# One TensorE matmul per sequence in place of a VectorE operation: the skip term of a state-space block

## The chip, the cores and the metric

The kernel runs on one core of a Trainium2 chip. The metric is device time in microseconds (us). Engines: TensorE (PE for matmuls, PEld for the loads of their weights), VectorE (DVE), ScalarE (ACT), GpSimd (POOL) and SyncE (SP), which issues DMAs.

## The reference, cut to what matters

Eight sequences of 512 tokens with 128 channels pass through two blocks, each added to the residual with a gate. All is float32.

```
x  = x + ga * attn(layernorm(x) * (1 + ca) + sa)
x  = x + gb * ffn (layernorm(x) * (1 + cb) + sb)

attn(h):  xc, z = h @ W_in.T;  xs = silu(conv3(xc))
          dt = softplus(...xs...) + 1e-5;  B, C = projections of xs
          s_t = exp(-exp(A_log) dt_t) s_(t-1) + B_t dt_t xs_t      (16 states)
          y  = C * sum_over_states(s) + D_param * xs
          return (y @ W_out.T) * silu(z)
ffn(x):   one shared and two routed nets 128 -> 512 -> 128 with relu, summed
```

The term at stake is the skip `D_param * xs`. It is one number per channel times `xs`, and since the output projection is linear, `y @ W_out.T` can be formed as the projection of `C * ssum` plus the projection of `xs` with weights `D_param * W_out`.

## The kernel before, in words

Channels lie on the 128 partitions, so a sequence is a tile of 128 x 512. A start phase does the first normalisation, the input projections, the convolution and SiLU for all eight sequences and leaves `xs_all` and `zs_all` (8 x 512 columns each) in the chip's memory; GpSimd also forms `w_taps` there (L962) and the first `u_two` (L926).

After that the program is a software pipeline of stages i = 0 to 9, each with 16 steps s. The order of the instructions on each engine is written out by hand, and the engines wait for one another by semaphores. In stage i:

- the scan over sequence i runs: ScalarE makes a decay per state (L533, a ring of three PSUM banks), VectorE runs one scan per state (L816), VectorE (L803) and GpSimd (L917) make the scans' second inputs in pairs of states, and GpSimd adds the pairs of results up (L937) and folds the two halves (`sum_pair`, L943);
- sequence j = i - 1 is mixed. TensorE forms `C` in PSUM bank 7, called `misc` (`c_projection`, L364, at s = 2, after a wait for the step size that VectorE's `dt_sum`, L769, makes at s = 2 too). VectorE's `combine` (s = 4) multiplies `misc` by `s_sum` in place (L833) and then makes `y_sb = xs * D + misc` (L835). TensorE projects `y_sb` into `misc` (`out_projection`, L368, at s = 5). VectorE's `residual1` (s = 6) gates it (L840) and adds the residual (L847). TensorE centres that (`centre2`, L372, s = 7), ScalarE squares it (L592), TensorE averages (`variance2`, L380), ScalarE takes the logarithm and the exponential (L596, L600), VectorE normalises (L853, s = 10), ScalarE modulates (L608), and TensorE's `gate` (L385, s = 11) follows;
- the 12 expert tiles of a sequence follow its `gate`: five in the same stage (s = 11 to 15), seven in the next (s = 0 to 6). A tile is a `hidden` matmul (L400), a ReLU on ScalarE (L616) and an `output` matmul (L409). TensorE also makes the B row (`b_projection`, L349, s = 8) and the step size (`dt_projection`, L357, s = 13) of sequence i + 2.

The mixing of the last sequence and what is left of the experts is in the `last_steps` of TensorE and ScalarE, where `out_projection(7)` stands between expert tiles.

A matmul of 128 x 128 weights by 512 float32 columns shows as two records on PE and two on PEld. `w_out` is a part of `wsq_sb`, which a DMA loads at the start; the column of `D_param` is a part of `cols_sb`.

What sets the order around the change: VectorE runs `combine` after the scan of s = 4 and `residual1` after the scan of s = 6; TensorE runs `out_projection` ahead of the expert tile of s = 5, with a wait for `y_done`. GpSimd's next `sum_pair` waits for `cs_done`, which L833 sends.

Of the kernel before, what the change touches and what calls it, by code (L numbers as in the profile page):

```python
# [8 lines left out]
ALU = mybir.AluOpType  # L9
ACT = mybir.ActivationFunctionType  # L10

BATCH, T, D = 8, 512, 128
# [38 lines left out]
def adaln_kernel(nc, x, xT, cols, conv_rows, wsq, wmod, wlow, w1, w2, ident, b_dram, outT):  # L51
    ctx = ExitStack()
    with ctx:
        def sb(name, shape, dt=FP32):
            return ctx.enter_context(nc.sbuf_tensor(name, shape, dt))

        def sem(name):
            return ctx.enter_context(nc.semaphore(name))
# [12 lines left out]
        mean_mat = sb("mean_mat", [128, 128])  # L71
        gate_diff = sb("gate_diff", [128, 1])
        gate_rep = sb("gate_rep", [128, 128])
        m_dt = sb("m_dt", [128, D])
        m_c = sb("m_c", [128, D])
        a_pos = sb("a_pos", [128, STATES])
# [10 lines left out]
        def col(name, i=0, n=1):  # L87
            return cols_sb[:, COLS[name][0] + i:COLS[name][0] + i + n]

        w_xc, w_z, w_out = (wsq_sb[:, k * D:(k + 1) * D] for k in range(3))  # L90
# [5 lines left out]
        xs_all = sb("xs_all", [128, BATCH * T])  # L96
# [22 lines left out]
        s_sum = sb("s_sum", [128, T])  # L119
        y_sb = sb("y_sb", [128, T])  # L120
# [14 lines left out]
        net_out, misc = bank[:, 6, :], bank[:, 7, :]  # L135

        ld_cols, ld_wsq, ld_wmod, ld_wlow = sem("ld_cols"), sem("ld_wsq"), sem("ld_wmod"), sem("ld_wlow")
        ld_w1, ld_w2, ld_ident, ld_xT = sem("ld_w1"), sem("ld_w2"), sem("ld_ident"), sem("ld_xT")
        ld_conv, taps_set = sem("ld_conv"), sem("taps_set")
        ld_x = [sem(f"ld_x_{n}") for n in range(len(X_LOADS))]  # L140
        cen_set, consts_set, gate_sub, gate_set = sem("cen_set"), sem("consts_set"), sem("gate_sub"), sem("gate_set")
        cond_done, mod_mm, mod_step, mod_done = sem("cond_done"), sem("mod_mm"), sem("mod_step"), sem("mod_done")
        low_mm, low_done, a_exp_done, a_ready = sem("low_mm"), sem("low_done"), sem("a_exp_done"), sem("a_ready")

# [8 lines left out]
        u_done, u_copied, decay_done, scan_done = sem("u_done"), sem("u_copied"), sem("decay_done"), sem("scan_done")  # L153
        bu_dve, bu_pool, added, sum_done = sem("bu_dve"), sem("bu_pool"), sem("added"), sem("sum_done")
        last_added = sem("last_added")
        c_mm, cs_done, y_done, o_mm = sem("c_mm"), sem("cs_done"), sem("y_done"), sem("o_mm")
        attn_done, x2_done, cen2_mm, sq2_done = sem("attn_done"), sem("x2_done"), sem("cen2_mm"), sem("sq2_done")
        var2_mm, ln2_done, rstd2_done = sem("var2_mm"), sem("ln2_done"), sem("rstd2_done")
        xn2_done, h2_done, gate_mm = sem("xn2_done"), sem("h2_done"), sem("gate_mm")
# [6 lines left out]
        def seq(tile, b):  # L166
            return tile[:, b * T:(b + 1) * T]
# [15 lines left out]
        def wait_bu_slot(eng, i, g):  # L183

            before = GROUPS * i + g - BU_RING
            if before >= 0:
                eng.wait_ge(scan_done, PAIR * before + PAIR)
# [58 lines left out]
        def _(pe):  # L246
# [89 lines left out]
            pe.wait_ge(ld_w2, 16)  # L336
            pe.wait_ge(gate_set, 1)
            pe.wait_ge(cen_set, 2)
            pe.wait_ge(conv_done, 2 * (BATCH - PE_TAPS))
            pe.wait_ge(xs_done, BATCH)  # L340
            pe.wait_ge(zs_done, BATCH)
# [23 lines left out]

            def out_projection(j):
                pe.wait_ge(y_done, j + 1)
                nc.tensor.matmul(misc, w_out, y_sb[:], start=True, stop=True).then_inc(o_mm, 1)  # L368

            def centre2(j):  # L370
                pe.wait_ge(x2_done, j + 1)
# [64 lines left out]
            for i in range(BATCH):  # L436
                j, f = i - 1, i - 2
# [244 lines left out]
        def _(dve):  # L682
# [147 lines left out]
            def combine(j):  # L830
                dve.wait_ge(c_mm, j + 1)
                dve.wait_ge(sum_done, j + 1)
                nc.vector.tensor_tensor(misc, misc, s_sum[:], ALU.mult).then_inc(cs_done, 1)  # L833
                dve.wait_ge(cs_done, j + 1)
                nc.vector.scalar_tensor_tensor(y_sb[:], seq(xs_all, j), col("d"), misc,  # L835
                                               ALU.mult, ALU.add).then_inc(y_done, 1)

            def residual1(j):
                dve.wait_ge(o_mm, j + 1)
# [33 lines left out]
            for i in range(BATCH + 2):  # L873
                j, f = i - 1, i - 2
# [30 lines left out]
        @block.gpsimd  # L905
        def _(pool):
            def first_rstd(n):
                first, end = X_LOADS[n]
                g = slice(CHUNKS * first, CHUNKS * end)
                pool.wait_ge(moments_done, 3 * n + 3)  # L910
                nc.gpsimd.tensor_tensor(a_rstd[:, g], a_var[:, g], half_neg[:, g], ALU.pow).then_inc(rstd_done, 1)  # L911

            def multiply(i, g):
                pool.wait_ge(u_done, i + 1)
                pool.wait_ge(b_loaded[g], 16 * (i + 1))
                wait_bu_slot(pool, i, g)
                nc.gpsimd.tensor_tensor(bu_ring[:, (GROUPS * i + g) % BU_RING], b_rep[:, g],  # L917
                                        u_two[:, i % 2].unsqueeze(1).to_broadcast([128, PAIR, T]),
                                        ALU.mult).then_inc(bu_pool, 1)

            def make_u(p):
                pool.wait_ge(dt_done, p + 1)
                if p >= 2:
                    pool.wait_ge(u_copied, p - 1)
                    pool.wait_ge(bu_pool, len(POOL_GROUPS) * (p - 1))
                nc.gpsimd.tensor_tensor(u_two[:, p % 2], dt_ring[:, p % DT_RING], seq(xs_all, p), ALU.mult).then_inc(u_done, 1)  # L926

            def add(i, g):
                pool.wait_ge(scan_done, STATES * i + PAIR * g + PAIR)
                if g == 1:  # L930
                    if i > 0:
                        pool.wait_ge(sum_done, i)
                    first = s_ring[:, (GROUPS * i) % S_RING]
                else:
                    pool.wait_ge(added, ADDS * i + g - 1)
                    first = s_acc[:]
                nc.gpsimd.tensor_tensor(s_acc[:], first, s_ring[:, (GROUPS * i + g) % S_RING], ALU.add).then_inc(added, 1)  # L937

            def sum_pair(i):
                pool.wait_ge(added, ADDS * i + ADDS)  # L940
                if i > 0:
                    pool.wait_ge(cs_done, i)
                nc.gpsimd.tensor_tensor(s_sum[:], s_acc[:, 0], s_acc[:, 1], ALU.add).then_inc(sum_done, 1)  # L943

            def residual2(f):
                pool.wait_ge(net_scaled, f + 1)
                if f > 0:
                    pool.wait_ge(stored, 16 * f)
                nc.gpsimd.tensor_tensor(out_sb[:], net_sb[:], x2_two[:, f % 2], ALU.add).then_inc(out_done, 1)  # L949

            def mask_second(j):
                pool.wait_ge(first_done, j + 1)
                if j > 0:
                    pool.wait_ge(hid_mm, TILES * j)
                nc.gpsimd.tensor_tensor(h2[:, 2], h2[:, 0], h2[:, 1], ALU.subtract).then_inc(second_done, 1)

            pool.wait_ge(consts_set, 3)

            def taps():
                pool.wait_ge(ld_conv, 16)  # L960
                pool.wait_ge(ld_wsq, 16)
                nc.gpsimd.tensor_tensor(w_taps[:], conv_rep[:], w_xc.unsqueeze(1).to_broadcast([128, TAPS, D]),  # L962
                                        ALU.mult).then_inc(taps_set, 1)

            def first_u():
                pool.wait_ge(xs_done, 1)
                make_u(0)

            first_rstd(0)
            taps()  # L970
            first_rstd(1)
            first_rstd(2)
            first_rstd(3)
            first_rstd(4)
            first_u()
            multiply(0, 0)
            for i in range(BATCH + 1):
                j, f = i - 1, i - 2
                scanning = i < BATCH
                for s in range(STATES):  # L980
                    if s == 0 and scanning and i > 0:
                        add(i - 1, GROUPS - 1)
                        sum_pair(i - 1)
                    if scanning and s == 1:
                        multiply(i, 3)
                    if s == (9 if i == 0 else 3) and i + 1 < BATCH:
                        make_u(i + 1)
                    if scanning and s in (4, 6, 8, 10, 12, 14):
                        add(i, s // 2 - 1)
                    if scanning and s == 7:  # L990
                        multiply(i, 6)
                    if 0 <= f < LAST and s == 9:
                        residual2(f)
                    if i + 1 < BATCH and s == 11:
                        multiply(i + 1, 0)
                    if 0 <= j < LAST and s == 14:
                        mask_second(j)
# [42 lines left out]
```

## Time and profile before

| what | value |
|---|---|
| median of 3 runs | 342.75 us (341.14 to 343.56) |
| the profiled execution, its own time | 342.79 us |
| its span | 341.0 us |
| around the span | 1.79 us |
| mean granted clock of TensorE over the span | 0.91 |

The span is the stretch from the first to the last instruction on the engines. A profile page gives the busy time of each engine, 40 slices of the span, the chain of work that ended last, and groups of instructions by line of the code. A timeline gives single instructions: start, duration, engine, line, what is written and read, and in brackets how long the engine sat idle before and who ended that. The granted clock is 1.00 for 2.4 GHz and 0.50 for 1.2 GHz.

### The profile page before, as it was taken

Reading aid. Unit: us, or ns where it says so; the run is one execution under the profiler, and the core shown is the slowest. Engines: PE = TensorE matmul, PEld = TensorE weight load, DVE = VectorE, ACT = ScalarE, POOL = GpSimd, SP = SyncE. Lnnn points to the kernel's source line nnn. Section 1 sums busy time; section 2 is a strip of 40 time slices with the busy share of each in tenths; the row PEclk is TensorE's granted clock in tenths of the full one; section 3 lists DMA queues with packets and bytes.
Section 4 is the critical chain, followed back from the end, with each engine's and each line's share of the span. In section 5 each row is a group of like instructions: output and inputs, shape, how many; then the busy total and the mean of one; then the engine's idle time right before and its main releaser. Section 6 shows DMA issues by size and latency. Waiting matters only on the chain.

```text
span 341.0 us, 2632 instructions
## 1 busy us (share of the span) xinstructions
PE 271.2 (80%) x592; PEld 109.7 (32%) x592; DVE 259.8 (76%) x348; ACT 216.2 (63%) x347; POOL 228.2 (67%) x118
## 2 busy tenths in 40 slices
PE   3799933004799969996999699699959995999995
PEld 3344400001144414432442244144414441443441
DVE  5594579999968998999899889978996998712000
ACT  1057996573558577858876886768676656534442
POOL 1412606999997799979979997998799877400100
PEclk9999995555569999999999999979987998999999
DMA  8946606744523326515441653154233000000000
GB/s 215 374 208 242 254 3 253 247 140 162 173 83 122 125 58 233 174 65 165 177 154 31 219 185 126 65 215 150 96 78 141 0 0 32 0 0 0 33 0 31
DMA packets 16048, 42.87 MB, mean 126 GB/s; under 512 B 1632, under 2 KB 6112, under 8 KB 15904
## 3 DMA queue, kind: packets, MB, share of 16 engines
q1 hardware_dynamic: 15744, 42.28, 36.5%
q10 hardware_dynamic: 288, 0.42, 0.4%
q8 instruction: 5, 0.08, 0.1%
q14 instruction: 11, 0.09, 0.1%
HBM read 40.34 MB, written 2.36 MB: 125 GB/s over the span
## 4 chain that ended last, share of the span: by engine, by line
PE 58%; ACT 18%; DVE 10%; issue 8%; POOL 2%; DMA 2%; SPq 1%; DVEq 0%; ACTq 0%; POOLq 0%
PE bank L400 22%; PE bank L409 20%; DVE s_ring L816 4%; PE bank L385 3%; PE bank L364 3%; ACT bank L533 2%; POOL s_acc L937 2%; ACT g_ring L616 2%; DMA wsq_sb<-in_wsq 2%; ACT h L608 2%; PE bank L372 2%; PE bank L368 2%; DVE bu_ring L803 2%; ACT net_sb L623 2%; DVE x_norm L853 1%
## 5 line engine op out<-in xcount | busy, mean ns | idle before, releaser
L816 DVE TENSOR_TENSOR_SCAN s_ring<-bank,bu_ring 128x512 f32<-128x512 f32 x128 | 152.2, 1213 | 19.0 <-ACT bank L533 18.5
L937 POOL TENSOR_TENSOR s_acc<-s_acc,s_ring 128x1024 f32<-128x1024 f32 x47 | 110.6, 2353 | 19.1 <-DVE s_ring L816 17.7
L616 ACT ACTIVATE g_ring<-bank,cols_sb 128x512 f32<-128x512 f32 x96 | 66.0, 688 | 67.2 <-PE bank L400 67.1
L400 PE MATMUL bank<-h,w_sb 128*128 128x512 f32 x192 | 102.9, 627 | 0.0
L409 PE MATMUL bank<-g_ring,w_sb 128*128 128x512 f32 x192 | 99.2, 602 | 0.0
L533 ACT ACTIVATE bank<-dt_ring,a_neg 128x512 f32<-128x512 f32 x128 | 87.4, 688 | 14.2 <-DVE s_ring L816 13.8
L917 POOL TENSOR_TENSOR bu_ring<-b_rep,u_two 128x1024 f32<-128x1024 f32 x24 | 56.6, 2360 | 0.1
L400 PEld LDWEIGHTS bank<-h,w_sb 128*128 128x128 f32 x192 | 38.7, 201 | 50.1 <-issue 48.9
L409 PEld LDWEIGHTS bank<-g_ring,w_sb 128*128 128x128 f32 x192 | 35.8, 193 | 51.5 <-issue 42.1
L803 DVE TENSOR_TENSOR bu_ring<-b_rep,bank 128x1024 f32<-128x1024 f32 x40 | 48.0, 1199 | 0.0
L937 POOL TENSOR_TENSOR s_acc<-s_ring 128x1024 f32<-128x1024 f32 x8 | 18.9, 2360 | 13.9 <-DVE s_ring L816 13.9
L949 POOL TENSOR_TENSOR out_sb<-net_sb,x_two 128x512 f32<-128x512 f32 x7 | 8.9, 1269 | 27.7 <-ACT net_sb L623 27.7
L385 PE MATMUL bank<-h,gate_rep 128*128 128x512 f32 x16 | 11.7, 822 | 19.4 <-ACT h L608 19.4
L364 PE MATMUL bank<-xs_all,m_c 128*128 128x512 f32 x16 | 9.7, 693 | 18.3 <-DVE dt_ring L769 18.3
L871 DVE TENSOR_TENSOR out_sb<-net_sb,x_two 128x512 f32<-128x512 f32 x1 | 0.7, 693 | 23.0 <-ACT net_sb L623 23.0
L911 POOL TENSOR_TENSOR a_rstd<-a_var,half_neg 128x8 f32<-128x8 f32 (+1 forms) x5 | 7.0, 1397 | 14.7 <-DVE a_var L715 14.7
L926 POOL TENSOR_TENSOR u_two<-dt_ring,xs_all 128x512 f32<-128x512 f32 x8 | 10.2, 1274 | 9.4 <-DVE dt_ring L769 9.4
L380 PE MATMUL bank<-sq,mean_mat 128*128 128x512 f32 x16 | 9.8, 700 | 4.8 <-ACT sq L592 4.8
L592 ACT ACTIVATE sq<-bank 128x512 f32<-128x512 f32 x8 | 4.8, 597 | 12.9 <-PE bank L372 12.9
L349 PE MATMUL bank<-xs_all,wsq_sb 128*16 128x512 f32 x14 | 8.4, 682 | 5.7 <-ACT b_sb L500 3.5
L357 PE MATMUL bank<-xs_all,m_dt 128*128 128x512 f32 x14 | 8.3, 678 | 4.7 <-DVE dt_ring L769 4.7
L474 ACT ACTIVATE zs_all<-bank,mod 128x512 f32<-128x512 f32 x8 | 6.1, 776 | 9.3 <-DVE b_gb L753 6.0
(97 smaller groups left out, 255.7 us busy)
## 6 DMA issues: line engine op xcount, KB each, us to landing
b_rep<-b_dram SPq DMA_DIRECT2D x64, 512.0 KB, 4.6
x_res<-in_xT SPq DMA_DIRECT2D x1, 2048.0 KB, 11.6
outT<-out_sb SPq DMA_DIRECT2D x8, 256.0 KB, 2.1
s_ring<-in_x SPq DMA_DIRECT2D x3, 512.0 KB, 8.0
w_sb<-in_w SPq DMA_DIRECT2D x2, 768.0 KB, 7.2
s_ring<-in_x SPq DMA_DIRECT2D x2, 256.0 KB, 4.0
wmod_sb<-in_wmod ACTq DMA_DIRECT2D x1, 384.0 KB, 3.8
b_dram<-b_sb SPq DMA_DIRECT2D x8, 32.0 KB, 3.9
```

The source lines that it names most:

```text
L364: nc.tensor.matmul(misc, m_c[:], seq(xs_all, j), start=True, stop=True).then_inc(c_mm, 1)
L380: nc.tensor.matmul(var_bank(j), mean_mat[:], sq2[:], start=True, stop=True).then_inc(var2_mm, 1)
L385: nc.tensor.matmul(misc, gate_rep[:], h2[:, 0], start=True, stop=True).then_inc(gate_mm, 1)
L400: nc.tensor.matmul(hidden_bank(n), w1_sb[:, e, m * 128:(m + 1) * 128], h2[:, e], start=True, stop=True).then_inc(hid_mm, 1)
L409: nc.tensor.matmul(net_out, w2_sb[:, e, m], g_ring[:, n % G_RING], start=(t == 0), stop=(t == TILES - 1)).then_inc(net_mm, 1)
L533: nc.scalar.activation(bank[:, q % A_RING, :], dt_ring[:, i % DT_RING], ACT.Exp, scale=a_neg[:, n:n + 1]).then_inc(decay_done, 1)
L616: nc.scalar.activation(g_ring[:, n % G_RING], hidden_bank(n), ACT.Relu, bias=col("b1", t)).then_inc(hid_done, 1)
L803: nc.vector.tensor_tensor(bu_ring[:, (GROUPS * i + g) % BU_RING], b_rep[:, g], u_ps.unsqueeze(1).to_broadcast([128, PAIR, T]), ALU.mult).t ...
L816: nc.vector.tensor_tensor_scan(s_ring[:, group % S_RING, n % PAIR], bank[:, q % A_RING, :], bu_ring[:, group % BU_RING, n % PAIR], 0.0, AL ...
L917: nc.gpsimd.tensor_tensor(bu_ring[:, (GROUPS * i + g) % BU_RING], b_rep[:, g], u_two[:, i % 2].unsqueeze(1).to_broadcast([128, PAIR, T]), ...
L926: nc.gpsimd.tensor_tensor(u_two[:, p % 2], dt_ring[:, p % DT_RING], seq(xs_all, p), ALU.mult).then_inc(u_done, 1)
L937: nc.gpsimd.tensor_tensor(s_acc[:], first, s_ring[:, (GROUPS * i + g) % S_RING], ALU.add).then_inc(added, 1)
```

## The change

The skip leaves VectorE. GpSimd makes `w_skip = w_out * D` once, between its first `u_two` and its first product for the scans. `out_projection` becomes two matmuls into the same bank that add up: `w_skip` by `xs`, then `w_out` by `y_sb`, both behind the wait for `y_done`. `combine` is one multiplication that writes `y_sb`. The semaphore `cs_done` goes, and `sum_pair` waits for `y_done` in its place.

```diff
+        w_skip = sb("w_skip", [128, D])
...
+            pe.wait_ge(skip_set, 1)
             pe.wait_ge(conv_done, 2 * (BATCH - PE_TAPS))
...
             def out_projection(j):
                 pe.wait_ge(y_done, j + 1)
-                nc.tensor.matmul(misc, w_out, y_sb[:], start=True, stop=True).then_inc(o_mm, 1)
+                nc.tensor.matmul(misc, w_skip[:], seq(xs_all, j), start=True, stop=False)
+                nc.tensor.matmul(misc, w_out, y_sb[:], start=False, stop=True).then_inc(o_mm, 1)
...
             def combine(j):
                 dve.wait_ge(c_mm, j + 1)
                 dve.wait_ge(sum_done, j + 1)
-                nc.vector.tensor_tensor(misc, misc, s_sum[:], ALU.mult).then_inc(cs_done, 1)
-                dve.wait_ge(cs_done, j + 1)
-                nc.vector.scalar_tensor_tensor(y_sb[:], seq(xs_all, j), col("d"), misc,
-                                               ALU.mult, ALU.add).then_inc(y_done, 1)
+                nc.vector.tensor_tensor(y_sb[:], misc, s_sum[:], ALU.mult).then_inc(y_done, 1)
...
             def sum_pair(i):
                 pool.wait_ge(added, ADDS * i + ADDS)
                 if i > 0:
-                    pool.wait_ge(cs_done, i)
+                    pool.wait_ge(y_done, i)
...
+            def skip_weights():
+
+                pool.wait_ge(ld_wsq, 16)
+                pool.wait_ge(ld_cols, 16)
+                nc.gpsimd.tensor_tensor(w_skip[:], w_out, col("d").to_broadcast([128, D]), ALU.mult).then_inc(skip_set, 1)
...
             first_u()
+            skip_weights()
             multiply(0, 0)
```

## Rows read from the trace of the kernel before

**Rows 1.** The page: busy time of each engine over the span.
```profile
PE 271.2 (80%) x592; PEld 109.7 (32%) x592; DVE 259.8 (76%) x348; ACT 216.2 (63%) x347; POOL 228.2 (67%) x118
```
**Rows 2.** The page: the chain that ended last, by engine.
```profile
PE 58%; ACT 18%; DVE 10%; issue 8%; POOL 2%; DMA 2%; SPq 1%; DVEq 0%; ACTq 0%; POOLq 0%
```
**Rows 3.** Windows from gate to gate (gates of i = 2 to 7), columns in the first line.
```profile
core 0: us, PE busy (x) PEld busy (x) DVE busy (x) ACT busy (x) POOL busy (x), PEclk, DMA share, GB/s
...
127.53:158.88 31.35, 27.94 (x62) 11.07 (x62) 28.84 (x29) 23.72 (x40) 28.25 (x15) 1.00 0.45 145
...
190.23:221.58 31.35, 27.94 (x62) 11.06 (x63) 28.83 (x29) 23.72 (x40) 28.22 (x15) 1.00 0.43 143
221.58:254.37 32.79, 28.44 (x61) 11.58 (x61) 28.91 (x29) 23.81 (x40) 28.25 (x15) 0.93 0.40 133
254.37:286.95 32.58, 28.38 (x58) 11.78 (x59) 28.14 (x28) 21.37 (x35) 26.67 (x13) 0.91 0.16 53
```
**Rows 4.** Timeline of stage i = 4, from `dt_sum` to `centre2`.
```profile
171.71 0.67 DVE L769 SCALAR_TENSOR_TENSOR dt_ring<-dt_log,bank 128x512 f32<-128x512 f32 x1
...
172.43 1.13 PE L364 MATMUL bank<-xs_all,m_c 128*128 128x512 f32 x2 [0.15 <-DVE dt_ring L769]
...
174.69 0.67 DVE L833 TENSOR_TENSOR bank<-bank,s_sum 128x512 f32<-128x512 f32 x1
...
175.40 0.75 DVE L835 SCALAR_TENSOR_TENSOR y_sb<-xs_all,cols_sb,bank 128x512 f32<-128x512 f32 x1
...
176.06 1.21 DVE L803 TENSOR_TENSOR bu_ring<-b_rep,bank 128x1024 f32<-128x1024 f32 x1
...
177.19 2.33 DVE L816 TENSOR_TENSOR_SCAN s_ring<-bank,bu_ring 128x512 f32<-128x512 f32 x2
...
178.54 1.02 PE L368 MATMUL bank<-y_sb,wsq_sb 128*128 128x512 f32 x2
...
179.40 1.02 PE L400 MATMUL bank<-h,w_sb 128*128 128x512 f32 x2
179.60 0.76 DVE L840 SCALAR_TENSOR_TENSOR bank<-bank,mod,zs_all 128x512 f32<-128x512 f32 x1
...
180.39 0.69 DVE L847 TENSOR_TENSOR x_two<-bank,x_res 128x512 f32<-128x512 f32 x1
...
183.88 1.02 PE L372 MATMUL bank<-x_two,cen 128*128 128x512 f32 x2
```
**Rows 5.** The chain in order of time: start, length, what; the gate of that stage.
```profile
190.23 1.12 PE bank L385 x2
```
**Rows 6.** Windows over the idle stretch of TensorE ahead of a gate (columns as in rows 3).
```profile
156.35:158.85 2.50, 0.00 (x0) 0.00 (x0) 2.00 (x3) 2.29 (x5) 2.50 (x2) 1.00 0.80 198
...
219.05:221.55 2.50, 0.00 (x0) 0.00 (x0) 2.00 (x3) 2.29 (x5) 2.50 (x2) 1.00 0.62 218
250.90:254.30 3.40, 0.00 (x0) 0.00 (x0) 2.75 (x3) 3.19 (x7) 3.40 (x3) 0.83 0.51 118
```
**Rows 7.** Timeline of stage i = 1, around `combine` and `residual1`.
```profile
78.94 0.70 DVE L833 TENSOR_TENSOR bank<-bank,s_sum 128x512 f32<-128x512 f32 x1
...
80.34 1.22 DVE L803 TENSOR_TENSOR bu_ring<-b_rep,bank 128x1024 f32<-128x1024 f32 x1
...
80.48 2.08 PE L368 MATMUL bank<-y_sb,wsq_sb 128*128 128x512 f32 x2 [1.58 <-DVE y_sb L835]
...
83.72 0.74 DVE L840 SCALAR_TENSOR_TENSOR bank<-bank,mod,zs_all 128x512 f32<-128x512 f32 x1
```
**Rows 8.** Timeline: two `hidden` matmuls (four records) at the clock of 0.50.
```profile
95.27 3.62 PE L400 MATMUL bank<-h,w_sb 128*128 128x512 f32 x4
```
**Rows 9.** Timeline of the last mixing.
```profile
301.69 1.02 PE L368 MATMUL bank<-y_sb,wsq_sb 128*128 128x512 f32 x2
302.55 1.02 PE L400 MATMUL bank<-h,w_sb 128*128 128x512 f32 x2
302.75 0.76 DVE L840 SCALAR_TENSOR_TENSOR bank<-bank,mod,zs_all 128x512 f32<-128x512 f32 x1 [4.53 <-PE bank L368]
```
**Rows 10.** GpSimd at the start: the group of `w_taps`, then the timeline to its first sum.
```profile
L962 POOL TENSOR_TENSOR w_taps<-conv_rep,wsq_sb 128x384 f32<-128x384 f32 x1 | 1.0, 997 | 4.3 <-DMA wsq_sb<-in_wsq 4.3
...
35.40 4.69 POOL L917 TENSOR_TENSOR bu_ring<-b_rep,u_two 128x1024 f32<-128x1024 f32 x2
...
47.53 2.34 DVE L816 TENSOR_TENSOR_SCAN s_ring<-bank,bu_ring 128x512 f32<-128x512 f32 x2 [2.30 <-ACT bank L533]
...
53.31 2.36 POOL L937 TENSOR_TENSOR s_acc<-s_ring 128x1024 f32<-128x1024 f32 x1 [13.22 <-DVE s_ring L816]
```

More of the change, by code:

```diff
@@ L140, in adaln_kernel @@
         ld_x = [sem(f"ld_x_{n}") for n in range(len(X_LOADS))]
-        cen_set, consts_set, gate_sub, gate_set = sem("cen_set"), sem("consts_set"), sem("gate_sub"), sem("gate_set")
+        cen_set, skip_set, consts_set, gate_sub, gate_set = sem("cen_set"), sem("skip_set"), sem("consts_set"), sem("gate_sub"), sem("gate_set")
         cond_done, mod_mm, mod_step, mod_done = sem("cond_done"), sem("mod_mm"), sem("mod_step"), sem("mod_done")
@@ L155, in adaln_kernel @@
         last_added = sem("last_added")
-        c_mm, cs_done, y_done, o_mm = sem("c_mm"), sem("cs_done"), sem("y_done"), sem("o_mm")
+        c_mm,  y_done, o_mm = sem("c_mm"), sem("y_done"), sem("o_mm")
         attn_done, x2_done, cen2_mm, sq2_done = sem("attn_done"), sem("x2_done"), sem("cen2_mm"), sem("sq2_done")
```

## The prediction

> **What bounds the kernel now.** I began with the page. By busy share TensorE (80%) and VectorE (76%) stand nearly level, GpSimd behind them [rows 1]; that alone can't say which of the two the change will touch, since it takes from one and gives to the other. The chain that ended last lies on PE for 58% and on VectorE for 10% [rows 2]. So I cut the span from gate to gate. The period is 31.35 us three times in a row (the gates at 127.53, 158.88 and 190.23 open such stretches), and in each VectorE is busy 28.84, GpSimd 28.25, TensorE 27.94 [rows 3]. All three are close; the order of the waits decides.
>
> The timeline of one stage gives that order. TensorE starts `c_projection` at 172.43 after only 0.15 us of idleness and has no further wait noted down to `centre2` at 183.88; the wait for `y_sb` isn't one, since L835 ends at 176.15 and L368 starts at 178.54, 2.39 us later [rows 4]. From `centre2`'s start to the gate at 190.23 [rows 5] run 6.35 us of a serial chain (square, average, logarithm, exponential, normalise, modulate), in which TensorE stands still for 2.50 us [rows 6]. So the loop of a stage is: TensorE's own queue from gate to `centre2`, then the normalisation. VectorE is nearly a second bound: its scans before `residual1` end at 177.19 + 2.33 = 179.52, and L368's records end at 178.54 + 1.02 = 179.56; L840 starts at 179.60 [rows 4]. The two arrive together, so the later of them will decide after the change.
>
> **The change part by part.**
>
> *Taken from VectorE.* L833 starts at 174.69 and L803 at 176.06, 1.37 us for the two operations. One operation with L833's duration of 0.67 is left, so 0.70 us a stage go [rows 4]. That `y_sb` now lies in SBUF and not in PSUM I cost at nothing: L847, which also reads PSUM and writes SBUF, takes 0.69 [rows 4], so at most 0.02 comes back.
>
> *Added to TensorE.* One matmul a stage in two records. A matmul in a filled queue moves the next one by 179.40 - 178.54 = 0.86 us [rows 4]; that is the term. From below it could cost nothing if it went into idle time, but it stands behind the wait for `y_done`, together with the projection that it precedes, in a stretch where TensorE has no gap. From above it costs a matmul at the lower clock, where two take 3.62 us, hence some 1.7 with the last one's overhang taken off [rows 8]. I take 0.86.
>
> The Trainium skill, "TensorE: Matmul & The Clock Gate", section "Back-to-back issue gap", puts an isolated bf16 matmul of N columns at N / 2.4 + 2.5 ns, which is 0.22 us for 512. Read as a price without regard to type, seven added matmuls would by it come to an estimated 1.5 us. The spacing of 0.86 us for these float32 matmuls [rows 4] disagrees with that reading, and the row is what I use.
>
> *Per stage, in the steady part.* VectorE reaches `residual1` 0.70 earlier, at 178.82; the second matmul ends 0.86 later, at 180.42. VectorE waits 1.6 us where it waited 0.04, `residual1` moves later by 0.86, and VectorE's saving is spent on waiting. Behind it nothing takes the shift back. `centre2` follows from TensorE's queue, which is later by 0.86; x2 was ready at 181.08, 2.80 us ahead of it, and keeps that distance [rows 4]. The normalisation follows `centre2`. VectorE's scans from `residual1` on, and through them the decays, GpSimd's sums and `dt_sum`, stand to `o_mm` as they did, so the 0.15 of waiting at L364 stays. GpSimd gets its sums' inputs before `residual1` a bit earlier, and it is busy 28.25 of what will be 32.21. So the period grows by the full 0.86.
>
> *How often.* This holds from `c_projection` to `centre2` in the stages i = 2 to 7, six times. The seventh is the last mixing: L840 there waits 4.53 us for L368, and L400 follows 0.86 later, a full queue again [rows 9]; what follows is TensorE's to the end. Seven times 0.86 is +6.0 us.
>
> *Stage i = 1* has no expert tiles, and TensorE waits there for `y_sb` for 1.58 us, at the lower clock: L368 takes 2.08 [rows 7]. `y_sb` will be ready at 78.94 + 0.70 = 79.64 instead of 80.43. The pair takes 2.08 + 1.7 = 3.8 us, so it ends near 83.5. VectorE arrives 0.70 earlier than 83.72, at 83.0 [rows 7]. The later one, 83.5, decides: -0.2 us. The bounds are -0.7 (VectorE alone decides) and +0.9 (the pair starts no earlier).
>
> *Start.* GpSimd gets one operation of 128 x 128. `w_taps`, with three times the columns, took 0.997 us, and from the group's 0.997 down to nothing is the range; near 0.4 seems right by size. It moves the two products that start at 35.40 by as much. What hides it: the first scan starts at 47.53 by a wait for a decay, the products were done at 40.09, and GpSimd then sits idle for 13.22 us [rows 10]. Cost nothing; if that cover were gone, 0.4 once. `skip_set` is reached long before TensorE's first `out_projection`. `y_done` for `cs_done` in `sum_pair` is the end of the same multiplication: nothing.
>
> *The clock.* The three periods of 31.35 have a granted clock of 1.00. The next has 0.93 and lasts 32.79, though the idle stretch of TensorE ahead of it, 2.50 us, is the same as ahead of the 158.88 gate [rows 3, 6]. So a fall of the clock from 2.4 to 1.2 GHz costs a stage 32.79 - 31.35 = 1.44 us, and the length of the gap alone doesn't decide whether it comes. The stage after it, with a gap of 3.40, has the lower clock inside the gap [rows 6] and 0.91 over its period [rows 3]. Of the four short gaps (before the gates of i = 2, 3, 4 and 5) one brought a fall. The added matmul leaves the gaps as long as they are and moves each stage by another 0.86 against wherever the falls come. Bounds: one fall fewer, -1.4, and three more, +4.3. As the rows give no reason for one gap in four rather than any other share, I take an even chance for each of the four, two falls, one more than in the profile: +1.4 us. This is the least certain term.
>
> **Sum.** 6.0 - 0.2 + 0 + 1.4 = +7.2 us. Against the profiled execution's own 342.79 us (span 341.0 and 1.79 around it, which stay) this gives 350.0 us. The median of the runs shown is 342.75, so nothing is to be added for that. Without the clock's term it would be 348.6.
>
> **The rivals.**
>
> *VectorE is the bound and gets its time back.* For it: 28.84 of 31.35 busy, and it reaches `residual1` within 0.04 us of TensorE. Against it: its arrival must not be later than `o_mm` for anything to be lost, and a chain on PE for 58%. The saving would be 8 x 0.70 = 5.6 us: 337.2 us. It decides only if TensorE's added 0.86 found an empty place before `residual1`. Chance 0.03.
>
> *The matmul is taken up.* TensorE has 3.4 us of idleness a stage, and the normalisation could absorb the shift if something other than `centre2` held it (a decay waiting for scans on ScalarE, say). Against it: that idleness lies after `centre2`, and L840 is tied to `o_mm` on one side and `centre2` to the queue on the other. Time then: 342.8 - 0.2 = 342.6 us. Chance 0.05.
>
> *The added matmul is cheap.* The matmul of float32 shows as two records, 0.43 us apart; if an accumulating pair shared work so that only one record's time were added, seven times 0.43 is 3.0 us, and with -0.2 and no more falls 345.6 us. Against it: the expert tiles' `output` matmuls accumulate too, and the filled queue holds 0.86 for each. Chance 0.02. The skill's rule above, read literally, goes the same way: by it the total without a change in the falls would be an estimated 344.1 us.
>
> *The clock turns against it in every stage.* All four short gaps bring a fall: 342.8 + 5.8 + 4.3 = 352.9 us. For it: a fall makes the next gap come later too, and the changed period may meet the same situation again and again. Chance for three more falls: 0.10.
>
> *The clock turns in favour.* No short gap brings a fall: 342.8 + 5.8 - 1.4 = 347.2 us. Chance 0.07.
>
> **How the numbers follow.** The forecast itself (0.86 in each of seven places, no to two more falls, 348.6 to 351.5) has 0.73. The range holds it and both cases of the clock, with half a microsecond or more for what runs differ by (341.14 to 343.56 before): 346.0 to 353.5. About what a measurement of this kernel can tell from no change is 1%, 3.4 us: the bounds are 339.3 and 346.2. Faster: 0.03 (VectorE's rival). Same: 0.05 for the matmul taken up and 0.02 for the cheap one: 0.07. Slower: 0.73 + 0.10 + 0.07 = 0.90.
>
> **What would show each step.** The skip matmul: four records of L368's kind per stage, the following expert matmul 1.72 after their start. VectorE: one operation of 0.67 to 0.69 where two stood, and a new wait of about 1.6 us at `residual1` for PE in the six stages. The period from gate to gate without a fall: 32.2 us. The distance of `centre2` to the gate: 6.35, unchanged. L364's wait for `dt_sum`: still 0.15. Stage i = 1: `residual1` near 83.5. GpSimd: an operation of about 0.4 us at 35 us and a shorter idle stretch ahead of its first sum. The clock: two of the short gaps with a fall. The prediction is wrong if the period stays near 31.35 or falls, which would mean that `centre2` wasn't held by TensorE's queue; if `residual1` doesn't wait, TensorE has room that I overlooked; and if the period grows by more than 0.9 at a clock of 1.00, the shift has pushed `dt_sum` behind TensorE.

## The result and the profile after

The changed kernel takes 351.93 us (median of 4 runs, 350.70 to 353.25) against 341.94 us (4 runs, 339.19 to 343.56). The ratio is 1.030 with an interval of 1.021 to 1.039: slower, by 10 us in the medians. The profiled execution took 350.74 us with a span of 348.9, so 7.95 us more than the one of before (342.79).

The page after: busy time and the chain that ended last.

```profile
PE 279.3 (80%) x608; PEld 113.5 (33%) x608; DVE 254.5 (73%) x340; ACT 216.1 (62%) x347; POOL 228.8 (66%) x119
...
PE 60%; ACT 17%; DVE 8%; issue 7%; POOL 2%; DMA 2%; SPq 1%; ACTq 0%; DVEq 0%; POOLq 0%
```

VectorE has lost 5.3 us of work [rows 1] and TensorE has gained 8.1 in sixteen more records, two for each sequence. The chain leans further onto PE [rows 2].

The timeline of stage i = 5 after, from `dt_sum` to `centre2` (L370 is the skip matmul, L371 the old one, L836 the one operation of `combine`), answers to [rows 4].

```profile
209.10 0.67 DVE L772 SCALAR_TENSOR_TENSOR dt_ring<-dt_log,bank 128x512 f32<-128x512 f32 x1
...
209.82 1.12 PE L366 MATMUL bank<-xs_all,m_c 128*128 128x512 f32 x2 [0.15 <-DVE dt_ring L772]
...
212.08 0.66 DVE L836 TENSOR_TENSOR y_sb<-bank,s_sum 128x512 f32<-128x512 f32 x1
...
213.79 2.39 DVE L819 TENSOR_TENSOR_SCAN s_ring<-bank,bu_ring 128x512 f32<-128x512 f32 x2
...
215.93 1.02 PE L370 MATMUL bank<-xs_all,w_skip 128*128 128x512 f32 x2
216.79 1.02 PE L371 MATMUL bank<-y_sb,wsq_sb 128*128 128x512 f32 x2
...
217.65 1.02 PE L403 MATMUL bank<-h,w_sb 128*128 128x512 f32 x2
217.85 0.76 DVE L840 SCALAR_TENSOR_TENSOR bank<-bank,mod,zs_all 128x512 f32<-128x512 f32 x1 [1.67 <-PE bank L371]
...
222.13 1.02 PE L375 MATMUL bank<-x_two,cen 128*128 128x512 f32 x2
```

Read it as two columns. TensorE: 215.93, 216.79, 217.65, each 0.86 after the last, with no gap where the new one stands. VectorE: its scans end at 216.18, and then it waits 1.67 us for L371. What it no longer computes it now waits for, and more. From L366 to L375 TensorE needs 12.31 us instead of 11.45.

Windows from gate to gate after, stages as in [rows 3] (gates of i = 2 to 7, then the last).

```profile
core 0: us, PE busy (x) PEld busy (x) DVE busy (x) ACT busy (x) POOL busy (x), PEclk, DMA share, GB/s
127.45:161.18 33.73, 30.34 (x65) 12.04 (x65) 28.24 (x28) 23.72 (x40) 28.30 (x15) 0.95 0.41 134
161.18:194.83 33.65, 30.25 (x65) 12.04 (x65) 28.23 (x28) 23.80 (x40) 28.31 (x15) 0.95 0.40 137
194.83:228.47 33.64, 30.25 (x64) 12.05 (x64) 28.12 (x28) 23.87 (x40) 28.30 (x15) 0.95 0.39 134
228.47:260.68 32.21, 27.84 (x63) 11.34 (x63) 28.13 (x28) 23.72 (x40) 28.26 (x15) 1.00 0.42 136
260.68:293.24 32.56, 28.36 (x61) 11.66 (x61) 27.49 (x27) 21.20 (x35) 26.74 (x13) 0.92 0.14 52
293.24:319.99 26.75, 26.13 (x55) 10.99 (x55) 10.35 (x12) 11.70 (x18) 5.92 (x3) 0.90 0.00 0
```

One period has a clock of 1.00, and it is 32.21 us: 31.35 plus 0.86. The other three of that kind have 0.95 and are 33.64 to 33.73, so a fall costs 1.43 to 1.52 here. Three of the four short gaps (TensorE's idle stretches of 2.5 us ahead of the gates of i = 2 to 5) brought one, where one of four did before.

The last two rows answer to 32.58 [rows 3] and to this one of before:

```profile
286.95:312.05 25.10, 24.48 (x53) 10.23 (x53) 11.01 (x13) 11.62 (x18) 5.93 (x3) 0.93 0.00 0
```

The difference of the spans, 7.9 us, in its parts: the first gate comes at 93.64 instead of 93.40, +0.2; from it to the next gate 33.81 instead of 34.13, -0.3; the four periods up to the gate of i = 6 together 133.23 instead of 126.84, +6.4; the period after that 32.56 instead of 32.58, nothing; the last one 26.75 instead of 25.10, +1.65; from the last gate to the end nothing. The pair of the last two is +1.63 for two added matmuls (1.72).

Stage i = 1 after and GpSimd's new operation, timeline (answers to [rows 7] and [rows 10]).

```profile
36.08 0.40 POOL L969 TENSOR_TENSOR w_skip<-wsq_sb,cols_sb 128x128 f32<-128x128 f32 x1
...
77.64 2.07 PE L366 MATMUL bank<-xs_all,m_c 128*128 128x512 f32 x2 [17.54 <-DVE dt_ring L772]
...
80.50 2.08 PE L370 MATMUL bank<-xs_all,w_skip 128*128 128x512 f32 x2 [0.78 <-DVE y_sb L836]
...
82.36 1.53 PE L371 MATMUL bank<-y_sb,wsq_sb 128*128 128x512 f32 x2
...
83.94 0.76 DVE L840 SCALAR_TENSOR_TENSOR bank<-bank,mod,zs_all 128x512 f32<-128x512 f32 x1
```

`c_projection` to L840 takes 6.30 us here instead of 6.89 (from 76.83 to 83.72 before): this is the one stage that gains, as the scans were what it waited for. Windows of `c_projection` to gate and gate to `c_projection`, first before, then after:

```profile
76.83:93.40 16.57, 10.12 (x10) 2.13 (x10) 16.50 (x17) 7.44 (x13) 16.28 (x8) 0.50 0.50 164
93.40:109.74 16.34, 16.18 (x31) 6.64 (x31) 12.05 (x13) 11.46 (x20) 14.28 (x8) 0.81 0.29 99
```

```profile
77.64:93.64 16.00, 10.49 (x12) 2.60 (x12) 15.85 (x16) 7.36 (x13) 15.70 (x8) 0.61 0.51 171
93.64:108.79 15.15, 15.00 (x30) 6.15 (x30) 12.05 (x13) 11.28 (x20) 14.85 (x8) 0.89 0.31 107
```

This `c_projection` itself starts 0.81 us later than before. Over all the traces this start lies between 75.81 and 77.64 where GpSimd's new operation is in the program and between 75.74 and 76.83 where it isn't. The ranges overlap, so no run ties the delay to the change.

### The profile page after: what moved, and what is told of

Its sections match the earlier page's. It is cut to its first block, busy times and chain, and to the rows that moved or that the text cites. A ratio compares the mean times of both kernels' runs of the same rounds, so it can differ in the third digit from the quotient of the medians.

```text
span 348.9 us, 2659 instructions
## 1 busy us (share of the span) xinstructions
PE 279.3 (80%) x608; PEld 113.5 (33%) x608; DVE 254.5 (73%) x340; ACT 216.1 (62%) x347; POOL 228.8 (66%) x119
## 4 chain that ended last, share of the span: by engine, by line
PE 60%; ACT 17%; DVE 8%; issue 7%; POOL 2%; DMA 2%; SPq 1%; ACTq 0%; DVEq 0%; POOLq 0%
PE bank L403 22%; PE bank L412 19%; PE bank L388 4%; DVE s_ring L819 4%; PE bank L366 3%; PE bank L370 2%; DMA wsq_sb<-in_wsq 2%; ACT bank L536 2%; PE bank L371 2%; POOL s_acc L937 2%; ACT g_ring L619 2%; ACT h L611 2%; PE bank L375 2%; ACT net_sb L626 2%; DVE x_norm L853 1%
## 5 line engine op out<-in xcount | busy, mean ns | idle before, releaser
L403 PE MATMUL bank<-h,w_sb 128*128 128x512 f32 x192 | 104.1, 634 | 0.0
L403 PEld LDWEIGHTS bank<-h,w_sb 128*128 128x128 f32 x192 | 39.4, 205 | 51.5 <-issue 50.1
L388 PE MATMUL bank<-h,gate_rep 128*128 128x512 f32 x16 | 12.6, 883 | 20.3 <-ACT h L611 20.3
L366 PE MATMUL bank<-xs_all,m_c 128*128 128x512 f32 x16 | 9.7, 693 | 18.3 <-DVE dt_ring L772 18.3
L840 DVE SCALAR_TENSOR_TENSOR bank<-bank,mod,zs_all 128x512 f32<-128x512 f32 x8 | 6.1, 759 | 16.3 <-PE bank L371 16.2
```

The lines of the kernel that those rows point to most:

```text
L366: nc.tensor.matmul(misc, m_c[:], seq(xs_all, j), start=True, stop=True).then_inc(c_mm, 1)
L388: nc.tensor.matmul(misc, gate_rep[:], h2[:, 0], start=True, stop=True).then_inc(gate_mm, 1)
L403: nc.tensor.matmul(hidden_bank(n), w1_sb[:, e, m * 128:(m + 1) * 128], h2[:, e], start=True, stop=True).then_inc(hid_mm, 1)
```

## The experiments

The theory Q: TensorE's own queue from gate to `centre2` sets the period, so each matmul in it costs its 0.86 us and VectorE's saving is spent on waiting. The rival V: VectorE carries a part of the period, and 0.86 is only what is left of a larger price and a saving. A second theory, C, is about the clock: the rest of the difference comes from falls ahead of the gates.

**VectorE's saving alone, and the matmul alone.** Both start from the changed kernel. e1 takes the skip matmul out; e2 keeps it and gives `combine` its two operations (L833 and L835) back. The edit of e1:

```diff
-                nc.tensor.matmul(misc, w_skip[:], seq(xs_all, j), start=True, stop=False)
-                nc.tensor.matmul(misc, w_out, y_sb[:], start=False, stop=True).then_inc(o_mm, 1)
+                nc.tensor.matmul(misc, w_out, y_sb[:], start=True, stop=True).then_inc(o_mm, 1)
```

> VectorE's saving alone: one operation in combine, and the skip matmul taken out, so the term D xs is left out of the output. Theory Q (TensorE's own queue from gate to centre2 sets the period, VectorE's 0.70 us is spent on waiting at residual1): the period without a fall of the clock stays 31.35 us, residual1 waits about 0.75 us for L368, and the time is that of the kernel before less 0.3 to 0.7 us from stage i = 1, so 341 to 342.5 us. Rival V (VectorE carries part of the period, and the added matmul costs more than its 0.86 us, so that the two only look like 0.86 together): a period of 30.7 to 31.1 us and 336 to 339 us.

Measured 341.70 us (12 runs) against 341.11 of the kernel before on the same chip, ratio 1.002 (0.998 to 1.006), inside Q's range. In its trace stage i = 1 is shorter, 15.77 us from `c_projection` to gate instead of 16.57; the medians don't show it.

> The added matmul alone: w_skip by xs is accumulated as in the changed kernel, but combine keeps both of its operations (the skip is counted twice in the output). Q: the saving was worth nothing outside stage i = 1, so the period without a fall is 32.21 us as in the changed kernel, residual1 waits some 0.9 us instead of 1.67, and the time is that of the changed kernel plus 0 to 0.7 us, 351 to 353.5 us. V: VectorE's two operations come back into the period, 32.5 to 32.9 us a stage and 355 to 357 us.

Measured 350.98 us (350.48 to 351.24), ratio 1.031 (1.026 to 1.036), at the lower end of Q's range. The periods of the two from gate to gate, one row of each at the full clock (columns as above, here and in all windows below), first e1:

```profile
160.88:192.23 31.35, 27.94 (x63) 11.07 (x63) 28.13 (x28) 23.72 (x40) 28.26 (x15) 1.00 0.44 146
```

and e2:

```profile
160.92:193.12 32.20, 28.80 (x64) 11.45 (x64) 28.83 (x29) 23.71 (x40) 28.25 (x15) 1.00 0.43 143
```

DVE is the third of the busy columns. Taking 0.70 us off it leaves the period at 31.35; putting them back leaves the changed kernel's at 32.20. The wait at `residual1` absorbs it, by the timelines of VectorE, of e1:

```profile
181.60 0.76 DVE L839 SCALAR_TENSOR_TENSOR bank<-bank,mod,zs_all 128x512 f32<-128x512 f32 x1 [0.81 <-PE bank L370]
```

and of e2:

```profile
182.50 0.76 DVE L843 SCALAR_TENSOR_TENSOR bank<-bank,mod,zs_all 128x512 f32<-128x512 f32 x1 [0.93 <-PE bank L371]
```

V falls. The median of e2 lies 10 us above the kernel before, like the changed kernel, though seven matmuls are 6.0 us.

The two traces bear on the rest too. Of the four short gaps one brought a fall in e1, as in the kernel before, and three did in e2 (periods of 33.65, 32.20, 33.90 and 33.69 us), as in the changed kernel. So with the added matmul more gaps brought a fall, in one trace of each kernel; why, no run shows. Nor is the price of a fall one number. In e1 the clock was low from the gate on, and the period was 2.80 us longer:

```profile
126.73:160.88 34.15, 30.76 (x62) 12.22 (x62) 28.23 (x28) 23.87 (x40) 28.30 (x15) 0.91 0.41 134
```

**The idle stretch filled.** Matmuls whose result nobody reads, in a bank that is free then, both for the kernel before (e3) and for the changed one (e4):

```diff
+            def keep_warm(f, n):
+                pe.wait_ge(net_scaled, f + 1)
+                for _ in range(n):
+                    nc.tensor.matmul(net_out, cen[:], seq(xs_all, 0), start=True, stop=True)
...
                     if i + 2 < BATCH and s == 8:
                         b_projection(i + 2, f)
+                    if rest and s == 8:
+                        keep_warm(f, 2 if i + 2 < BATCH else 3)
```

> The kernel before, with idle TensorE time ahead of the gates of stages i = 2 to 7 filled by matmuls whose result nobody reads (two, and three where no b_projection runs), behind scale_net. Theory C (each fall of the clock ahead of a gate costs 1.4 us and comes from that idle stretch): no fall at any gate from i = 2 on, all short-gap periods 31.35 us, the one fall of the short gaps (1.4 us) and those of i = 6 and 7 (about 1 us each) gone: 338 to 340 us, with a smaller spread from run to run than the 4.4 us of the kernel before. Rival: falls come in spite of the work, or the fillers delay the gate: 341 to 344 us.

> The changed kernel with the same fillers. Q with C: every period from i = 2 to 5 is 32.21 us, and the time is that of the kernel before with fillers plus seven times 0.86 less some 0.6 us from stage i = 1, so 5.4 us more than it: 343.5 to 345.5 us. If the clock had no part in the change's 10 us, the difference of the two filled kernels is 8 to 10 us. If V, the difference is as Q's, so e1 and e2 tell those apart.

Measured: e3 334.09 us (333.66 to 334.52), ratio 0.981 (0.978 to 0.985) to the kernel before; e4 340.36 us (339.24 to 343.37), 1.002 (0.998 to 1.006). Both are well below what I expected; the difference of the two medians, 6.3 us, was to be 5.4. The runs of e4 lie in two groups, seven from 339.2 to 340.4 us and five from 342.5 to 343.4; the middle of the lower group is 5.6 us above e3. The timeline of e3 shows the fillers (L415) between `b_projection` and a gate that comes no later for them (6.35 us after L372):

```profile
149.65 1.02 PE L372 MATMUL bank<-x_two,cen 128*128 128x512 f32 x2
...
152.41 1.03 PE L349 MATMUL bank<-xs_all,wsq_sb 128*16 128x512 f32 x2
...
153.38 1.98 PE L415 MATMUL bank<-xs_all,cen 128*128 128x512 f32 x4
...
156.00 1.13 PE L385 MATMUL bank<-h,gate_rep 128*128 128x512 f32 x2 [0.64 <-ACT h L615]
```

Windows of e3, first the period from the first gate, then those of one stage and of the last two:

```profile
93.38:124.66 31.28, 29.80 (x67) 11.75 (x67) 28.83 (x29) 23.71 (x40) 28.73 (x16) 1.00 0.30 106
124.66:156.00 31.34, 29.85 (x66) 11.74 (x67) 28.83 (x29) 23.71 (x40) 28.23 (x15) 1.00 0.43 144
...
250.03:280.10 30.07, 28.43 (x64) 11.83 (x65) 28.03 (x28) 21.20 (x35) 26.67 (x13) 1.00 0.15 57
280.10:303.68 23.58, 22.95 (x52) 9.63 (x52) 11.67 (x13) 11.62 (x18) 5.93 (x3) 1.00 0.00 0
```

and of e4:

```profile
124.33:156.53 32.20, 30.71 (x68) 12.12 (x69) 28.12 (x28) 23.71 (x40) 28.28 (x15) 1.00 0.42 142
...
253.13:284.06 30.93, 29.29 (x67) 12.21 (x67) 27.39 (x27) 21.20 (x35) 26.69 (x13) 1.00 0.15 54
284.06:308.50 24.44, 23.81 (x55) 10.01 (x55) 10.91 (x12) 11.62 (x18) 5.92 (x3) 1.00 0.00 1
```

Every period of the two, from the first gate to the last, has a clock of 1.00. Row by row e4 is 0.86 longer, from first to last: the price of the matmul free of the clock. From the first gate to the end of the span e3 takes 332.6 - 93.38 = 239.22 us and e4 337.5 - 92.19 = 245.31, 6.09 more for seven matmuls. And e3 shows what I had undervalued: the last two periods shrink by 2.51 us (from 32.58 [rows 3]) and 1.52 (from 25.10), not by 1 each. The period from the first gate is shorter by 2.85 (from 34.13), as the clock was up there at once, but that isn't shown to be the fillers' doing: none of them stands ahead of this gate, and in e5, with the same fillers, this period has a clock of 0.94 and lasts 33.08 us. The Trainium skill says in "TensorE: Matmul & The Clock Gate", section "What's actually happening", that the default is the throttled state and that activity lifts it; these rows agree, 1.00 in all periods of e3 and e4 and 0.90 to 0.95 in five of the six shown above without them.

**The saving again, with the idle stretch filled (e5), and three times the dose (e6).** e5 is e1 with the fillers; e6 is e4 with the skip matmul written three times.

> One operation in combine and no skip matmul (D xs is left out), with the fillers ahead of the gates, so that the clock's falls don't blur the comparison. Theory Q: VectorE's saving is worth nothing from stage i = 2 on: periods of 31.35 us as in the filled kernel before, 0.8 us of waiting at residual1, and 333 to 334.5 us beside 334.09. Rival V: at least a third of 0.70 us comes out of each of six periods, so periods of 31.1 us or less and 332.5 us or less.

Measured 334.08 us (332.45 to 336.16) beside e3's 334.09. The medians agree, but the runs spread over 3.7 us where e3's spread over 0.9, so they still hold something that the fillers don't take away. The period is the firmer evidence:

```profile
125.92:157.27 31.35, 29.85 (x67) 11.74 (x67) 28.13 (x28) 23.72 (x40) 28.25 (x15) 1.00 0.42 146
```

> The changed kernel with fillers, and the skip matmul three times (D xs counts three times in the output). Q: each added matmul costs its place in TensorE's queue whatever the number: period 31.35 + 3 x 0.86 = 33.9 us, VectorE waits 1.67 + 1.72 = 3.4 us at residual1, and the time is that of the changed kernel with fillers plus 14 x 0.86 = 12.0 us and some 3 us from stage i = 1, 351.5 to 356 us. Rival: the first matmul's price holds only because its weights or its accumulation are new in the queue (a fixed cost), so the second and third cost clearly less than 0.8 each and the time stays below 350 us.

Measured 357.07 us (355.87 to 357.68), above the range (351.5 to 356), but the period is as Q has it, 31.35 + 3 x 0.86:

```profile
131.51:165.44 33.93, 32.43 (x73) 12.89 (x73) 28.13 (x28) 23.72 (x40) 28.28 (x15) 1.00 0.41 135
```

The wait at `residual1` is 3.39 us. Of the 16.7 us above e4, 12.0 are the fourteen matmuls; `c_projection` to gate in stage i = 1 takes 19.24 us instead of 16.38, +2.9; and the stretch from that gate to the next `c_projection` takes 15.06 instead of 13.48, +1.6, which I hadn't counted: the clock wasn't up there.

**Stage i = 1 filled too.** First with matmuls behind scans of stage 0 and two in stage i = 1 (e7 before, e8 after).

> The kernel before with the fillers and five more: three behind scans of stage 0, one behind c_projection and one behind out_projection of stage i = 1. Theory C: the clock is up when stage i = 1 begins, so c_projection, out_projection, centre2 and variance2 take 1.0 us there where they took 2.08; one or two of these microseconds are on the path: 331.5 to 333.5 us beside 334.09. Rival: stage i = 1 is VectorE's, so nothing is gained or the fillers stand in the way: 334 to 336 us.

> The changed kernel with the same fillers from stage 0 on. Its time with the fillers ahead of the gates alone came in two heaps, 339.2 to 340.4 and 342.5 to 343.4 us. If the second heap comes from a late rise of the clock in stage i = 1, this kernel has one heap, 5.2 to 6.2 us above the kernel before with the same fillers. If it stays in two heaps, their cause lies elsewhere.

Measured: e7 336.27 us (334.90 to 337.76), e8 342.26 us (341.07 to 342.96), 6.0 apart. e7 is its rival's case and even 0.3 us above it, and the gain that theory C expected, 331.5 to 333.5 us, didn't come. e8 lies in one group and in its range above e7. Windows of e7, `c_projection` to gate and gate to `c_projection`:

```profile
75.74:92.31 16.57, 9.21 (x14) 2.77 (x14) 16.50 (x17) 7.36 (x13) 16.27 (x8) 0.81 0.48 160
92.31:108.03 15.72, 15.57 (x30) 6.48 (x30) 12.05 (x13) 11.38 (x20) 14.25 (x8) 0.84 0.28 103
```

The first took 16.57 us in e3 and in the kernel before as well, at clocks of 0.55 and 0.50: that stretch is VectorE's (16.50 busy), and faster matmuls give it nothing. The row of e3:

```profile
76.81:93.38 16.57, 10.08 (x11) 2.13 (x11) 16.50 (x17) 7.44 (x13) 16.28 (x8) 0.55 0.49 166
```

In the second, e3 needed 13.48. As the matmuls before the gate were quick, TensorE then stood still for 4.26 us and the clock was down again. So the next try puts the fillers ahead of that gate (e9, e10):

```diff
                     if mix and s == 2:
                         c_projection(j)
+                    if i == 1 and s == 2:
+                        fill(1)
...
+                    if i == 1 and s == 5:
+                        fill(1)
...
+                    if i == 1 and s == 8:
+                        fill(2)
```

> The kernel before with fillers ahead of the gates of i = 2 to 7 and four in stage i = 1: one behind c_projection, one behind out_projection, two behind b_projection. Theory S (the spread and the offset that are left between filled kernels come from whether the clock is up when the first expert tiles of stage i = 1 run: gate to c_projection took 13.48 us with it up, 15.3 to 15.7 with it down): with the idle stretch ahead of that gate filled too, the stretch from that gate to c_projection is 13.5 us and the time is 333 to 334.5 us in one heap. Rival: at the lower clock the fillers reach past the time at which h is ready and delay the first gate, 335 to 337 us.

> The changed kernel with the same fillers. S: the stretch from the first gate to c_projection is 13.5 us too, one heap, and the two kernels with equal clocks differ by the seven added matmuls less what stage i = 1 gives back: 6.0 - 0.6 to 6.0 - 0.2, so 5.4 to 5.8 us more than the kernel before with these fillers, 339 to 340.5 us. Rival: a part of the change's price isn't these seven matmuls, and the difference is 7 us or more, or 4.5 us or less.

Measured: e9 334.24 us (333.28 to 334.99), ratio 0.980 (0.975 to 0.986); e10 339.69 us (338.60 to 342.78), 0.996 (0.992 to 1.000). 5.45 us apart, inside S's 5.4 to 5.8. e9 and e10, `c_projection` to gate and gate to `c_projection`:

```profile
76.41:92.97 16.56, 11.18 (x18) 3.43 (x18) 16.49 (x17) 7.35 (x13) 16.27 (x8) 0.86 0.51 165
92.97:106.45 13.48, 13.33 (x31) 5.51 (x31) 11.94 (x13) 11.28 (x20) 13.26 (x8) 1.00 0.32 116
```

```profile
76.62:92.39 15.77, 11.95 (x21) 4.03 (x21) 15.73 (x16) 7.35 (x13) 15.48 (x8) 0.85 0.50 156
92.39:105.86 13.47, 13.32 (x30) 5.50 (x30) 11.93 (x13) 11.27 (x20) 13.25 (x8) 1.00 0.40 134
```

Seven matmuls cost 6.0, and stage i = 1 gives back 16.56 - 15.77 = 0.8 us where the pair doesn't run at the lower clock: 5.2 in all. One thing isn't settled: ten of e10's twelve runs lie from 338.6 to 340.4 us and two at 342.5 and 342.8, so the one group that S expected isn't there. The trace of e10 is of the lower group, whose middle is 5.3 us above e9; what makes the upper one, here and in e4, stays open. The mean clock doesn't sort them: two of e4's upper five have 0.943, more than any of its lower seven.

e3 and e9 beat both kernels, by 1.9 and 2.0% against the one before; between them there is no difference that these runs show, as the clock was at 1.00 behind the first gate in e3 too.

The skip matmul couldn't be tried where TensorE is idle: its sum is held in `misc`, which the normalisation uses then, and by the order of the code the bank of the fillers takes the experts' sum from s = 12 on, before `out_projection` could add to it. Nor could it run ahead of the wait for `y_done`, since VectorE still reads C from `misc`.

## Why the prediction held, and where it was off

*The queue's price, 7 x 0.86 = 6.0 us.* Right. 32.21 after, 32.20 in e2 and e4, 33.93 with three; 6.09 from e3 to e4 between first gate and end. The dose of e6 adds 0.86 for each. The estimate of 0.22 us worked out from the Trainium skill, "TensorE: Matmul & The Clock Gate", section "Back-to-back issue gap", for a bf16 matmul and read without regard to type, isn't what these float32 matmuls cost.

*VectorE's saving is spent on waiting.* Right. Forecast was a wait of 1.6 us at `residual1`, measured 1.67; e1 and e5 show that the saving alone moves no period. The rival by which VectorE gets its time back (337.2 us) is excluded by them, that of the matmul taken up is excluded by every period at a clock of 1.00, that of the cheap one by e6.

*The unchanged parts.* In stages i = 2 to 6, `centre2` to gate 6.35 us, the wait of L366 for `dt_sum` 0.15 us, GpSimd's operation 0.40 us ahead of an idle stretch of 13 us: as forecast.

*Stage i = 1, -0.2 us.* Undersized: `c_projection` to gate takes 16.57 us before and 16.00 after, so -0.57; e4, at a clock of 0.55, has 16.38, the forecast's -0.2. In the profiled execution the clock rose during the pair (0.61 over that stretch), so L371 took 1.53 instead of 2.08. I had let the lower clock stand for the whole stage. The upper bound there, +0.9, was also a slip: a pair that starts at 80.48 and takes 3.8 us ends near 84.3, 0.6 behind 83.72.

*The start, nothing.* In the profiled executions `c_projection` of stage i = 1 comes 0.81 us later after the change. The sum has no term for how much this start differs from trace to trace.

*The clock, +1.4 us.* The direction was right, the term mis-sized, and its basis was thin. One fall more was the forecast, two more came (three gates of four), +2.9 us at 1.43 each; the even chance for each gap had no ground in the rows, and the single price of 1.44 was 2.80 in e1. Against that the clock was up earlier behind the first gate: gate to `c_projection` took 15.15 us instead of 16.34, -1.2. I had looked at the four short gaps alone, not at how late the clock rises in stage i = 1. So 6.0 - 0.57 + 0.8 + 2.9 - 1.2 makes the 7.9 us by which the spans differ, and that this lies so near to 7.2 is in part luck: errors of both signs cancel. The medians are 10 us apart and not 7.95. Two of the four runs after took 353.11 and 353.25 us, at a mean clock of 0.898, where the profiled one had 0.912, which puts their median 1.19 us above it; and the profiled run of before lies 0.85 above the median there. For those two runs the rival with a fall at all four short gaps (352.9 us) isn't excluded. Of the 10 us, 5.45 (e9 to e10) to 6.3 (e3 to e4) are left between the filled kernels, and the rest is put down to the clock, by the difference; which gates fell in each run is not in a trace, so that part is argued, not shown gate by gate.

## What to carry to other kernels

Before work is moved from one engine to another, find which queue the loop runs through: an engine with the larger busy time (28.84 of 31.35 us here) can be made faster without any gain, while the one with the smaller (27.94) pays for each added matmul in full, if its idle time lies in one stretch behind a serial chain and not where the work is put. Count with the clock as a term of its own: compare kernels with the idle stretch filled, and take the difference from periods with the same granted clock, as medians can hold more than that (the two groups of e4 and e10, the spread of e5). And where the loop has an idle stretch ahead of a block of matmuls, matmuls that nobody reads can pay: 7 us in the medians here. Of the 8.3 us between the two profiled executions, 1.44 + 2.51 + 1.52 = 5.5 lie behind gates that have fillers ahead of them.

## What the runs showed of the hardware

- Two or three unread matmuls in an idle stretch of 2.5 to 3.5 us kept the granted clock at 1.00 from the gate of i = 2 to the last gate (e3, e4; 0.97 and 0.98 from there to the end), and the kernel before went from 341.11 to 334.09 us with them. With the gap left at 2.5 us in each stage, the clock fell at one gate of four before and in e1, and at three of four after and in e2.
- A fall made the period 1.43 to 1.70 us longer where the clock fell during or behind the gate (before, after, e2), and 2.80 where it was low from the gate on (e1).
- Runs of the same kernel differ in granted clock and time together: among those of the kernel before beside e5 to e8, 338.59 us had a mean clock of 0.924 and 343.60 us one of 0.910.
- The same VectorE-bound stretch took 16.57 us at a clock of 0.50 and at 0.81.
